# One core of Trainium2, a four-part language model tower: the second attention's running state as 64x64 blocks per head, and new order tables for four engines

### What does this kernel compute?

```python
q = q * SCALE                       # SCALE = 64 ** -0.5
a = sigmoid(x @ w_a + b_a)          # per head and feature
a_cum = exp(cumsum(log(clip(a)), axis=tokens))
q = q * a_cum
k = k / max(a_cum, 1e-8)
sim = einsum('bhid,bhjd->bhij', q, k)          # 8 heads of 64
out = einsum('bhij,bhjd->bhid', where(j > i, 0, sim), v)
return out.reshape(b, n, 512) @ w_out + b_out
```

### What does the change do?

The state is made in 64x64 blocks, one per head: 8 products of 128 tokens by 64 keys by 64 values in place of 4 of 128 by 128 by 128. The two heads of a pair write to the lower and the upper 64 partitions of the same 64 columns, so the state fills 256 columns of bank 7. ACT copies 256 columns in place of 512. `old` reads its weights from columns 0 to 63 for both heads. And the tables of POOL, PE, ACT and DVE are new; the one of SP is not. Each new table holds the same words as the old one.

```diff
@@ ORDER
     "pool": (
-        "L2.0 B0.5 A0.3 L3.0 B1.5 A1.3 H0.6 B2.5 D0.3 A2.3 B3.5 H1.6 D1.3 F0.3 A3.3 D2.3 H2.6 I0.1 F1.3 I1.1 H3.6 D3.3 "
+        "L2.0 A0.3 B0.5 A1.3 L3.0 B1.5 H0.6 D0.3 B2.5 F0.3 A2.3 D1.3 B3.5 H1.6 F1.3 A3.3 H2.6 D2.3 F2.3 I0.1 D3.3 I1.1 "
...
@@ section_G on PE
                     def old(j, m):
                         g, r = j // 2, j % 2
                         return pe.matmul(part[r][side[m ^ r], g * P:(g + 1) * P],
-                                         ss[(n - 1) % 2][side[m], j, side[m]], qq[side[m], j, tk],
+                                         ss[(n - 1) % 2][side[m], j, 0:HD1], qq[side[m], j, tk],
                                          start=False, stop=False, skip_group_check=True)
...
                     wait(pe, "S.act2.s", state(n) - 1)
                     for j in range(PAIRS):
-                        last = pe.matmul(bank[7][:, j * P:(j + 1) * P], kt[state(n) % 2][:, j, :], vv[:, c, j * P:(j + 1) * P],
-                                         start=(c == 0 and j == 0), stop=True, skip_group_check=True)
+                        for m in range(2):
+                            last = pe.matmul(bank[7][side[m], j * HD1:(j + 1) * HD1], kt[state(n) % 2][:, j, side[m]],
+                                             vv[:, c, (2 * j + m) * HD1:(2 * j + m + 1) * HD1],
+                                             start=(c == 0 and j == 0), stop=True, skip_group_check=True)
                     did(last, "S.pe2.kv", state(n))
@@ section_G on ACT
-                    did(act.activation(ss[k][:].rearrange("p a b -> p (a b)"), bank[7][:], ACT.Copy, scale=HD1 ** -0.5),
+                    did(act.activation(ss[k][:, :, 0:HD1], bank[7][:, 0:PAIRS * HD1].rearrange("p (a b) -> p a b", a=PAIRS),
+                                       ACT.Copy, scale=HD1 ** -0.5),
                         "S.act2.s", state(n))
```

### Where does the old version spend its time?

One profiled execution on the slowest core, in us unless ns is written; L12 is line 12 of the kernel. 1 busy time (PEld: TensorE's weight loads), 2 busy tenths in 40 slices (PEclk: granted clock), 3 DMA queues, 4 the chain that ended last, 5 costly groups with the idle time before them and its releaser, 6 DMA issues.

```text
span 371.6 us, 9933 instructions
## 1 busy us (share of the span) xinstructions
PE 345.4 (93%) x3309; PEld 272.4 (73%) x3309; DVE 277.3 (75%) x901; ACT 213.3 (57%) x496; POOL 119.5 (32%) x127
## 2 busy tenths in 40 slices
PE   2899687899999999999999999978998999999995
PEld 2668575568535997548966479734897999999995
DVE  1767789699999993987979989798774774344366
ACT  1248495595559944471465255751337877865772
POOL 6815420060002410100020067137351275657700
PEclk9999999899999999999999999995998999999999
DMA  5698499900000000000000076001012213431172
GB/s 133 188 416 292 141 290 290 290 28 2 0 0 4 2 3 2 2 1 2 2 4 1 2 249 251 16 0 52 25 55 70 64 45 90 129 97 50 33 257 85
DMA packets 25032, 33.98 MB, mean 91 GB/s; under 512 B 4674, under 2 KB 19786, under 8 KB 24600
## 3 DMA queue, kind: packets, MB, share of 16 engines
q1 hardware_dynamic: 22200, 27.52, 24.0%
q0 software_dynamic: 2784, 5.84, 5.1%
HBM read 19.14 MB, written 14.40 MB: 90 GB/s over the span
## 4 chain that ended last, share of the span: by engine, by line
PE 65%; DVE 13%; issue 6%; ACT 6%; DMA 4%; POOL 4%; POOLq 1%; SPq 0%; DVEq 0%; ACTq 0%
PE bank L1098 8%; PE bank L1109 7%; PE bank L965 6%; PE bank L906 4%; PE bank L926 4%; PE bank L919 4%; PE bank L959 3%; PE bank L947 3%; PE bank L1049 2%; POOL dealt L761 2%; PE bank L1056 2%; PE bank L999 2%; PE bank L980 2%; PE bank L1011 2%; PE bank L847 1%
## 5 line engine op out<-in xcount | busy, mean ns | idle before, releaser
L1361 ACT ACTIVATE ht<-bank,arena 128x128 f32<-128x128 f32 x156 | 43.5, 371 | 11.3 <-PE bank L1098 10.9
L1109 PE MATMUL bank<-big,ht 128*128 x312 | 39.7, 275 | 0.1
L761 POOL DMA_INDIRECT dealt<-xy,arena x32 | 32.1, 1003 | 21.9 <-DVE arena L1734 12.3
L1109 PEld LDWEIGHTS bank<-big,ht 128*128 128x128 f32 x312 | 37.1, 192 | 0.2 <-issue 0.2
L769 POOL DMA_INDIRECT experts_out<-arena x27 | 27.5, 1019 | 22.8 <-DVE arena L1843 16.4
L965 PE MATMUL bank<-xT_f,wq 128*128 128x512 f32 x64 | 32.5, 643 | 1.2 <-DVE lb L1628 1.2
L751 POOL TENSOR_TENSOR arena<-arena 128x8 f32<-128x8 f32 x4 | 7.6, 1897 | 73.0 <-DVE arena L1657 64.0
L717 POOL TENSOR_TENSOR sq<-kab,sq 128x512 f32<-128x512 f32 x4 | 5.2, 1311 | 57.2 <-ACT kab L1215 57.2
L965 PEld LDWEIGHTS bank<-xT_f,wq 128*128 128x128 f32 x64 | 12.1, 200 | 14.5 <-issue 11.7
L1620 DVE TENSOR_TENSOR_SCAN lb<-la 128x512 f32<-128x512 f32 x16 | 19.5, 1217 | 1.4 <-PE bank L1005 0.8
L1308 ACT ACTIVATE arena<-bank 128x512 f32<-128x512 f32 x12 | 6.9, 591 | 23.5 <-PE bank L992 21.4
(11 more groups left out here) (314 smaller groups left out, 926.5 us busy)
## 6 DMA issues: line engine op xcount, KB each, us to landing
dealt<-w1s SPq DMA_DIRECT2D x3, 1768.5 KB, 15.3
big<-in_tv SPq DMA_DIRECT2D x2, 2048.0 KB
big<-in_ew SPq DMA_DIRECT2D x16, 256.0 KB, 4.6
dealt<-w1s SPq DMA_DIRECT2D x2, 1572.0 KB, 22.1
arena<-dealt SPq DMA_DIRECT2D x27, 65.5 KB, 1.8
wq<-in_wq SPq DMA_DIRECT2D x1, 1024.0 KB, 15.5
vv<-experts_out SPq DMA_DIRECT2D x2, 512.0 KB, 5.0
out<-h SPq DMA_DIRECT2D x3, 256.0 KB, 2.2
```

The costliest lines, as they stand in the source:

```text
L761: pool.indirect_dma_start(xs, bass.IndirectOffsetOnAxis(ap=goal[b][:, k, t:t + 1], axis=0), xy[b % 2][:, k, t, :], None).then_inc(s_deal[b ...
L1109: last = pe.matmul(p[:, 0:D], hid[n % DEEP][:, c * P:(c + 1) * P], big[:, bass.ds(e * FF + (E * FF + c * D), D)], start=(c == 0), stop=(c ...
L1361: last = act.activation(hid[n % DEEP][:, c * P:(c + 1) * P], of("K.up", n)[:, c * P:(c + 1) * P], ACT.Gelu, bias=eb1[:].rearrange("p e c - ...
```

### How long did it take before?

| | us |
|---|---|
| median of 3 runs | 373.32 (371.65 to 375.35) |
| the profiled execution's own time | 373.77 |
| its span, first to last instruction | 371.6 |
| PE busy | 345.4 |
| DVE busy | 277.3 |
| ACT busy | 213.3 |
| POOL busy | 119.5 |

### What was predicted before the run?

PE was taken to bound the kernel from 67.6 to 237.3 us. Terms -2.6 - 0.3 - 0.7 - 0.7 + 0.5 = -3.8 us gave 370.0 from 373.77 or 369.5 from 373.32; predicted 369.8, range 366.3 to 374.0.

### What happened to the run time?

The changed kernel takes 366.6 us (median of 20 runs, 364.64 to 370.43), the kernel before in runs of its own beside it 372.8 us (20 runs, 368.43 to 375.41). The forecast was 369.8 us with a range of 366.3 to 374.0.

What follows compares the result with a forecast made beforehand.

Steps and rivals of the forecast that it cites:

- rival 2: PE's clock stays up around the third sequence's router, where it fell before: 3.6 us less, 366.2 us; chance 13%.
- What bounds the kernel: From 67.6 to 237.3 us PE is busy 169.41 of 169.70 us; only less PE work shortens this stretch.
- State products: Nine state groups in PE's full stretch each save 0.44 us, less 0.15 per tiling change: 2.6 us saved.
- rival 1: Weight loads of the state products come one after another, 0.80 us a group, so little is saved: 372.9 us; chance 18%.
- Three groups in the deal: The other three state groups lie in the deal's stretch, where PE waits anyway: counted as nothing.
- I2.2: DVE's step for the third sequence's router no longer stands behind another DVE step of 0.33 us: 0.3 us saved.
- The allowance: New waits in PE's full stretch, where groups stand closer to what feeds them: 0.5 us lost.
- in the middle that it did not have: Sign of a wrong prediction: PE shows idle time in the middle that it did not have before.
- The rank count: Third sequence's rank count on PE comes earlier, so DVE's 0.68 us idle ahead of its ranks goes: 0.7 us saved.
- The tail: In the experts' stretch POOL's new order removes PE's 0.71 us wait for DVE ahead of its last group: 0.7 saved.
- Z0.0 behind G14.1: DVE's tile tables now follow a chunk; not needed until the scatters have landed, so it costs nothing.
- Rival 3: Longer PE idle time makes the clock fall in the front too: 373.7 us for two falls, up to 375.3; chance 12%.

Runs made afterwards that it cites:

- e3: The changed kernel with each state group's four products of one column half first, then the four of the other half; 370.3 us, ratio 0.9958 to before.
- e2: The kernel before with the four new tables, keeping the old products and the copy of 512 columns; 371.2 us, ratio 0.9991 to before.
- f3: The kernel before with the four new tables, old products and copy, plus seven turns of useless products in PE's waits; 367.1 us, ratio 0.9872 to before.
- f4: The changed kernel plus seven turns of useless products in PE's waits; 365.9 us, ratio 0.9827 to before.
- f1: The kernel before plus seven turns of useless products in PE's waits, nothing else changed; 368.8 us, ratio 0.9895 to before.
- g4: The changed kernel plus seven turns of useless products, with PE's rank count moved behind five groups of the next chunks; 370.0 us, ratio 0.9983 to before.
- e4: The changed kernel with one DVE turn moved: the tile tables again ahead of a chunk, as before; 366.5 us, ratio 0.9859 to before.
- e1: The changed kernel (new products, shorter copy) with the four tables of before; 372.9 us, ratio 0.9971 to before.
- g1: New products, old tables, seven turns of useless products in PE's waits, and 24 more useless products of 8 columns ahead; 369.4 us, ratio 0.9995 to before.

### Why the prediction came out as it did

The sign was right and the range held. The time was 3.2 us too high, and the sum of -3.8 us is right in one large term, wrong in three smaller ones, and lacks one as large as the largest. That the range held is in part luck: 366.6 lies outside the forecast's own 368.0 to 371.5, in the 365.5 to 368 that stood for rival 2, and the range reaches so low only because that rival had its 13%.

- **What bounds the kernel.** Right: 2.3 us less of PE's work in the full stretch made this stretch shorter by as much, and 0.21 us less on ACT for each copy (384 ns measured, 380 forecast) by nothing (e3 against e2).
- **State products, -2.6.** Right, 0.3 to 0.7 too large: 2.30 us (e2 against changed) and 1.9 (f3 against f4), both in traces. The levels have 3.5 and 2.0 for the same two pairs. The parts of the term: a group 0.50 us where 0.45 was taken, from records 0.031 apart where 0.028 was; and a change of tiling 0.12 where 0.15 was. Over the stretch: the nine groups, each to the next product, save 8.89 - 5.63 = 3.26 us against e2, and 2.30 remain, so the nine changes more in this stretch cost 0.96, 0.11 each. Record by record the two traces drift apart by 0.09 ahead of each of the five groups that stand behind whole-array products, and mostly by 0.10 behind those that stand ahead of them. That is near the lower of the forecast's bounds, and half of the upper, 0.20.
- **The Trainium skill's rules.** "Mode switching requires drain" (TensorEngine Tiling (Array Packing), Key Properties) is borne out, by 0.09 to 0.12 us. The rule of rival 1 (TensorE: Matmul & The Clock Gate, Part 3, "The mechanism"), that a load overlaps with products in flight only in another row group, would have left nothing to gain from alternating columns, since every tile here has all rows. 0.050 us a record without alternation and 0.031 with it speak against it in that form. Whether it is the loads that overlap or the products the traces don't separate.
- **Three groups in the deal, 0.** Right, by e3.
- **I2.2, -0.3.** From the third sequence's last L1005 to the router it is 10.52 or 10.53 us in the five traces with the old order and 10.13 or 10.14 in the nine with the new, so PE's router does come 0.38 earlier. But DVE still has F3.33 to do: from the same L1005 to the rank sums it is 22.85 us in f1 and 22.87 in f3. The work was moved and nothing was saved; that is the 0.4 us between 12.33 and 12.73.
- **The allowance, +0.5.** Right in kind: the new order has the wait of 0.35 us at 121.71. It makes up for the earlier router, so that f1 and f3 differ by 0.03 from front to router. Idle time "in the middle that it did not have" was also one of the prediction's own signs of being wrong.
- **The rank count, -0.7: the step that failed.** "This saves 0.7 us" took an idle time of DVE from a stretch with a mean clock of 0.79 as a property of the order. At full clock the old order doesn't have it: in f1 the count is done 0.7 us before DVE starts on it. The same 0.7 us is a part of what the clock costs, and would have been counted twice had the clock been in the sum. g4 shows that the count can become critical, but where it stood before it wasn't.
- **The tail, -0.7.** Failed too: "PE can have this 0.7 back" has no trace to bear it out. 0.71 us became 0.81. At full clock f1 waits 0.68 us ahead of its last group, f3 waits nowhere longer than 0.23, and both take 86.1 us for the stage: the wait went and no time came back.
- **Z0.0 behind G14.1, nothing.** Right in its result (e4), though the reason given was too easy: Z0.0 stands in the changed kernel's chain and ties with the scatters.
- **Rival 2, the clock, 13%.** It is about half of the gain: 2.7 of 5.0 us on the mean, or 1.9 of 4.4. It had been set aside as an alternative to the forecast, with a small chance, when it adds to it; its list of falls lacks the one at 68.2, which cost 1.6 us; and the forecast compared single profiles, in which the falls are different ones each time. The two traces with the old tables and no fillers (before, e1) both have falls between 237 and 262 us; the four with the new tables and no fillers (changed, e2, e3, e4) have none, and with fillers none has one with either order. The mean clocks say the same (0.9844 and 0.9847 with the old tables, 0.9894 in e2, 0.9927 to 0.9934 in e3, e4 and changed). So the new tables have something to do with it. Which of their moves does it is not shown: PE's idle time at the router is nearly the same (1.67 for 1.88 us), and the next one is 0.70 us where it was 1.17. No experiment moved these by themselves.
- **Rival 3, slower.** It didn't happen as described: the 67.6 us of the front are at clock 1.00 in the changed kernel. Falls at its end do occur with either order (before, e1, e4), and f3, f4 and g4, with the new order, have one at 52 to 56 us, as e1 has at 59 and f1 at 49 with the old. In its sum, 373.7 for two falls is 0.2 too high: 369.8 + 3.7 is 373.5.
- **The rest of e1** is settled only in part. New products in the old order ought to have 2.3 us; they have 17 changes of tiling more than the kernel before, where the new order has 10 more, some 0.7 us; and a pause of 1.15 to 2.51 us. g1 against f1, from front to router, is 0.21 us longer with a pause of 1.15 in it, so 0.9 us are gained without it. By the levels e1 is 1.1 us above before, which these terms don't reach. That products and tables pay only together, by 4.6 us more than their sum in the levels, is thus explained only for the part that the pause and the changes of tiling make.

### What carries over to other kernels?

Before taking an idle time out of a profile as something to win, look at the clock of its stretch: a wait behind a fall of the clock may be the fall, and disappears with it. Compare kernels at the same mean clock, over the runs, before a difference of one per cent is put down to the code; a few useless products in the waits show, over several runs, what the clock costs. Products that are cut into column tiles pay only if neighbours alternate the columns, and the gain can be lost again in changes of tiling and, it seems, in a long program without loops in how fast its instructions come.

### What did the runs show of the hardware?

- Eight products of 128x64 with 64 moving columns, alternating between two halves of the columns: 0.031 us a record. The same, one half after the other: 0.050. Four products of 128x128 with 128 columns: 0.89 us to the next product, what the eight take when they don't alternate (0.90).
- A change of PE's tiling: 0.09 to 0.12 us.
- PE pauses of 0.73 to 2.51 us inside groups without a wait, always behind product 1103 or 1104 of the program whatever stands there, in a stretch of the program where the products are small. Put down in the trace to nothing ("issue"). In all seven PE goes on 2.5 to 2.9 us after the start of a packet on the queue "instruction".
- 3.0 us for each 0.01 of mean clock, in a kernel whose PE is busy 92% of the span; a single fall at the front's end costs 1.6 us. Runs of one and the same kernel have mean clocks from 0.968 to 0.995 (before), and that is nearly all of their spread.
